# Moving five pieces of VectorE's routing work between the shared-expert blocks that run ahead of the experts

**Profiler page.** The page is one execution under the profiler, slowest core; times in us unless marked ns, Lnnn a source line. Parts: engine busy times, 40 slices in busy tenths (PEclk is TensorE's granted clock), DMA queues, the critical chain, the costliest instruction groups (busy, mean ns, idle before and its releaser), DMA issues.

```text
span 1000.3 us, 25270 instructions
## 1 busy us (share of the span) xinstructions
PE 975.2 (97%) x8054; PEld 798.4 (80%) x8054; DVE 562.6 (56%) x1411; ACT 509.3 (51%) x1250; POOL 545.3 (55%) x513
## 2 busy tenths in 40 slices
PE   9998999999999999999999999999999999999986
PEld 4665666688887888888788878788888887888865
DVE  4998687745544455554545545444454554445776
ACT  3776354355454554554445545444554554544556
POOL 4554027758633238624864025086898860885881
PEclk9999999999999999999999999999999999999999
DMA  6959024364442333353334214229864881895683
GB/s 228 247 139 179 1 60 131 92 180 130 154 118 77 104 90 97 97 170 99 101 96 143 48 48 132 54 53 195 116 96 81 127 120 44 124 133 83 96 163 109
DMA packets 168050, 113.85 MB, mean 114 GB/s; under 512 B 113596, under 2 KB 160191, under 8 KB 166848
## 3 DMA queue, kind: packets, MB, share of 16 engines
q0 software_dynamic: 29808, 58.37, 27.9%
q1 hardware_dynamic: 115888, 33.15, 15.8%
q10 hardware_dynamic: 22304, 21.76, 6.4%
HBM read 47.09 MB, written 43.12 MB: 90 GB/s over the span
## 4 chain that ended last, share of the span: by engine, by line
PE 79%; POOL 6%; DVE 6%; issue 3%; DMA 3%; ACT 1%; SPq 1%; ACTq 0%; DVEq 0%; POOLq 0%
PE psA L1063 49%; PE psB L1094 19%; PE psA L1011 5%; POOL y_sum L754 3%; POOL rows_by_place L690 2%; DMA rows_by_place<-y_rows,place 2%; PE psB L1097 2%; DVE g_lo L1495 1%; PE psC L1045 1%; PE psA L1094 1%; SPq L516 1%; DVE g_hi L1495 1%; DVE psC L1485 1%; PE psB L1024 1%; DMA y_sum<-rows_by_place,place 1%
## 5 line engine op out<-in xcount | busy, mean ns | idle before, releaser
L869 ACT ACTIVATE sil<-psA 128x256 f32<-128x256 f32 (+1 forms) x456 | 178.8, 399 | 287.3 <-PE psA L1063 266.9
L1485 DVE SCALAR_TENSOR_TENSOR g<-psA,sil 128x256 f32<-128x256 f32 (+1 forms) x160 | 71.9, 450 | 307.0 <-ACT sil L869 306.5
L754 POOL DMA_INDIRECT y_sum<-rows_by_place,place x128 | 200.1, 1563 | 81.3 <-issue 37.7
L1063 PE MATMUL psA<-xb_odd,work 128*128 128x256 f16 x1980 | 221.1, 273 | 0.3 <-issue 0.2
L1063 PEld LDWEIGHTS psA<-xb_odd,work 128*128 128x128 f16 x1980 | 193.3, 98 | 23.7 <-issue 1.3
L1094 PE MATMUL psB<-work,g_hi 128*128 128x256 f16 x1260 | 211.4, 273 | 0.2
L1063 PE MATMUL psA<-xb,work 128*128 128x256 f16 x1782 | 199.0, 273 | 3.9 <-DMA row_weights<-rows_by_place 1.7
L1063 PEld LDWEIGHTS psA<-xb,work 128*128 128x128 f16 x1782 | 173.6, 98 | 26.1 <-issue 6.2
L1485 DVE SCALAR_TENSOR_TENSOR psC<-psA,sil 128x256 f32<-128x256 f32 (+3 forms) x296 | 133.1, 449 | 82.7 <-ACT sil L869 77.8
L1094 PE MATMUL psB<-work,g_lo 128*128 128x256 f16 x630 | 171.7, 273 | 0.0
L701 POOL DMA_INDIRECT rows_by_place<-y_rows,place x96 | 94.9, 988 | 136.6 <-DMA rows_by_place<-y_rows,place 121.8
(11 more groups left out here) (176 smaller groups left out, 1031.9 us busy)
## 6 DMA issues: line engine op xcount, KB each, us to landing
stage<-wpack POOLq DMA_DIRECT2D x9, 2176.0 KB, 9.0
rows_by_place<-eb ACTq DMA_DIRECT2D x57, 256.0 KB
work<-xT SPq DMA_DIRECT2D x7, 512.0 KB, 5.7
work<-half_beta SPq DMA_DIRECT2D x6, 512.0 KB, 4.7
work<-x_tok POOLq DMA_DIRECT2D x6, 512.0 KB, 6.9
rows_by_place<-eb ACTq DMA_DIRECT2D x6, 384.0 KB
rows_by_place<-zeros SPq DMA_DIRECT2D x1, 2112.0 KB, 13.1
rows_by_place<-y_rows,place POOLq DMA_INDIRECT x128, 2.5
```

The lines of the kernel that those rows point to most:

```text
L754: pool.indirect_dma_start(out=y_sum[:, n, :], out_offset=None, in_=xs, in_offset=bass.IndirectOffsetOnAxis(ap=place[:, k, n:n + 1], axis=0 ...
L869: act.activation(sil[r0:r0 + n, c % SLOTS, 0:T], psA[0:n, chunk_bank(c, T), 0:T], ACT.Silu, scale=1.0 / (XS * WS)).then_inc(silu_ready, 1)
L1063: last = pe.matmul(dst, W[:, ws, k, ci, :], xb[slot][:, KD * xs_ + k, 0:T], start=(k == 0 and n == 0), stop=(k == KD - 1 and n == 2))
L1485: dve.scalar_tensor_tensor(gated_rows(g, c, 0, n, T), src, 1.0 / (XS * WS), sil[r0:r0 + n, c % SLOTS, 0:T], ALU.mult, ALU.mult).then_inc(g ...
```

**Timings so far.**

| what | value |
|---|---|
| median of 3 runs | 1002.87 us (1002.38 to 1006.61) |
| the profiled execution | 1002.12 us, span 1000.3 us |
| PE busy | 975.2 us, 97% of the span |
| DVE busy | 562.6 us, 56% |
| ACT busy | 509.3 us, 51% |
| POOL busy | 545.3 us, 55% |
| granted TensorE clock | 0.999 |
| chain that ended last | PE 79%, POOL 6%, DVE 6%, issue 3%, DMA 3% |

**Reference program.**

```python
# x: (2, 2048, 256); E = 8 experts, K = 4 chosen, H = 682
x = layernorm(x + recurrence_layer(x, ...))
gate = einsum('bsd,ed->bse', x, Wg) + routing_bias
_, top_idx = top_k(gate, K)
mask = one_hot(top_idx, E).sum(-2)
weights = softmax(where(mask > 0, gate, -inf)) * mask
out = swiglu(x, Ws1, Ws2, Ws3)                      # shared expert, every row
h1 = einsum('bsd,ehd->ebsh', x, W1)
h2 = einsum('bsd,ehd->ebsh', x, W2)
eo = einsum('ebsh,edh->ebsd', sigmoid(h1) * h1 * h2, W3)
out = out + einsum('ebsd,bse->bsd', eo, weights)
return layernorm(x + out)
```

**Change tried.** Nothing is computed that was not computed before; five pieces change their place in the order of VectorE and TensorE.

- Block 0: `choose` (a replacing of the chosen values, tile by tile) was done for 8 tiles beside chunk 1 and for the other 24 after the block. Now 20 of those 24 are done beside chunk 2, and 4 after the block.
- Block 1: the two matmuls of `ranks` were between TensorE's `up` and `down`; now they come after chunk 1 of `up`. `shift` moves from chunk 1 to chunk 0, `low_half(4, ...)` from chunks 2 and 3 to 1 and 2, and `count`, which reads what `ranks` made, from behind the block to chunk 3.
- Behind block 1: the first half of `largest_keys` moves from block 2's chunk 0 to ahead of `add_shared(1)`.
- Block 2: the second half of `largest_keys` and `places` move from chunk 1 to chunk 0, `weigh` from chunk 2 to chunk 1.

```diff
-            ffn_block(SH, 1, TL, early_slot(1), between=ranks)
+            ffn_block(SH, 1, TL, early_slot(1), beside=lambda c: ranks() if c == 1 else None)
@@ chosen_late
                 largest(EARLY_TILES, NT)
-                choose(EARLY_CHOSEN, NT)
+                choose(EARLY_TILES, NT)
@@ routed_beside
                     if g == 0 and c == 1:
                         chosen_early()
-                    elif g == 1 and c == 1:
+                    elif g == 0 and c == 2:
+                        choose(EARLY_CHOSEN, EARLY_TILES)
+                    elif g == 1 and c == 0:
                         shift()
-                    elif g == 1 and c in (2, 3):
-                        low_half(4, c - 2)
-                    elif g == 2 and c < 2:
-                        largest_keys(c * NT // 2, (c + 1) * NT // 2)
-                        if c == 1:
-                            places()
-                    elif g == 2 and c == 2:
+                    elif g == 1 and c in (1, 2):
+                        low_half(4, c - 1)
+                    elif g == 1 and c == 3:
+                        count()
+                    elif g == 2 and c == 0:
+                        largest_keys(NT // 2, NT)
+                        places()
+                    elif g == 2 and c == 1:
                         weigh()
@@
             chosen_late()
             add_shared(0, ahead_tiles(0))
             ffn_block(1, TL, beside=routed_beside(1))
-            count()
             place_keys()
+            largest_keys(0, NT // 2)
             add_shared(1, ahead_tiles(1))
```

**After the run.** The edit hardly moved the run time (-0.39%).

The kernel after takes 999.63 us (median of 20 runs, 997.06 to 1002.99) against 1003.19 us before (median of 20 runs, 999.84 to 1006.61). The ratio of the runs is 0.9961, with a 95% interval of 0.9951 to 0.9971: 3.6 us less by the medians, 2.9 to 4.9 us by the interval. The change is faster, by less than half a per cent. In the two profiled executions the granted TensorE clock was 0.999 before and 0.998 after, so the clock does not explain the shorter span.

The account below looks back on a forecast made before the run. TensorE, busy 97% of the span, was taken as the bound, so only its waits between 90 and 200 us could go: 1.5 + 1.7 + 0.3 = 3.5 us, 1002.9 - 3.5 = 999.4 us, range 997.2 to 1001.8.

Parts of the forecast that it names:

- 1.5 us up to block 2: Blocks 1 and 2: gain from the 1.67 us wait going while about 1 us of wait stays at block 2.
- 1.7 us ahead of the first expert: Before the first expert: TensorE's 1.7 us wait for the load of row weights goes.
- 0.3 us of small waits: Between 90 and 200 us: small TensorE waits go, adding 0.3 us to the sum.
- the wait of 1.67 us goes wholly: Chunk 1 of block 1: moving 20 of 24 tiles takes about 2.8 us from ahead of reading block 0's sums.
- a wait of about 1 us was kept: Chunk 1 of block 2: the 0.94 us wait stays about 1 us, as TensorE arrives 1.67 us earlier.
- The reason given: Block 1, chunk 3: count (2.55 us) holds back the rest of the block's products by nearly as much as it frees.
- The danger that was named: Block 1: count makes low halves late for down matmuls; with the shifted scatter meeting other work, 1004.4 us.
- starts about 4 us earlier: Scatter ahead of the experts: 1.5 us from earlier gains, the rest from one chunk earlier in block 2.
- move forward unchanged: After the stretch: the other scatters and the experts just move forward.

**Why the prediction was right.**

**The direction and the size hold.** Forecast were 999.4 us, in a range of 997.2 to 1001.8 us, from a kernel of 1002.9 us; measured were 999.63 against 1003.19 us. The change is faster because TensorE, which is busy 97% of the span, lost two waits ahead of the experts: 1.67 us at the second chunk of block 1, until VectorE had read the sums of block 0, and the wait of 1.74 us ahead of the first expert, of which 0.38 us stayed. From the start of block 1 to the first expert it needs 82.08 us instead of 85.35 us, 3.27 us less, where 3.5 us had been summed. By terms: 1.5 us up to block 2 were forecast and 1.53 measured, 1.7 us ahead of the first expert and 1.36 measured, 0.3 us of small waits and 0.38 measured. The time by the medians fell by 3.6 us; the 0.3 us between the two lie within the interval of 2.9 to 4.9 us.

**The sums of block 0 are read in time.** It was said that the wait of 1.67 us goes wholly, as 20 of 24 tiles of replacing (VectorE's marking of the chosen values) leave the place ahead of the reading. It went. With this piece moved alone the stretch took 83.30 us, 2.05 us less than before, and the time was 1001.03 us, ratio 0.9973 (0.9960 to 0.9986). In its new place the replacing of the 20 tiles takes 2.8 us and cost next to nothing: VectorE's next product in block 0 began at 105.75 instead of 105.63 us, and block 0 ended when it did. Besides the wait, block 1 itself was 0.16 us shorter.

**At block 2 a wait of about 1 us was kept, and 1.24 us were measured.** The reason given was that count, moved into block 1, holds that block back by nearly as much as it frees. That step was mis-sized: count (VectorE's sums of rows per expert, 2.5 us) holds the block back by 1.5 us and frees 1.0 us. With count put back behind block 1 the wait was 2.25 us and the stretch 82.99 us. The danger that was named, count making block 1 late for its own down matmuls, did not come: from the start of block 1 to that of block 2 TensorE took 16.18 us with count in the block and without it. The wait stays in spite of it because TensorE arrives 1.8 us earlier and because half of the keys (the search for the places of the rows), 1.19 us, now lie ahead of the sums. That the gain up to here came out at 1.53 us where 1.5 us were said is in part luck: the wait was 0.24 us longer than forecast, and the 0.16 us by which block 1 became shorter besides its wait had not been forecast.

**The row weights are in time.** The forecast was that the scatter, by which GpSimd writes the rows where the first expert reads them, starts about 4 us earlier, which covers the wait and TensorE's earlier arrival. It started at 138.50 instead of 142.35 us. With the places and weights of rows left where they were in block 2 and the rest of the change made, the scatter started at 141.23 us and TensorE waited 1.24 us for the row weights again, and 0.30 us for a product in block 2 (83.32 us for the stretch, ratio 0.9980, 0.9966 to 0.9995).

**One mechanism was not foreseen.** The load of the row weights was taken to move with the start of the scatter, 4 us. It moved by 7.0 us, from 196.33 to 189.36 us. The last three writes ahead of it had each begun during a pass of VectorE over staged weights and took 1.47 to 1.64 us instead of 1.0 us; 3.85 us earlier they get through just ahead of the first pass. That is 1.76 us of the 3.12 us by which the way from the first scatter to the load became shorter (53.98 us before, 50.86 us after); the rest lies in the scatters before them and in their landing. With only those passes moved later in the kernel before and nothing else changed, the writes fell to 1.00, 1.00 and 0.97 us and the load was issued 2.4 us earlier behind the first scatter.

The forecast of the time did not hang on this, by an estimate from the rows: TensorE comes to the first expert at 194.7 us, and the row weights, there at 198.2 us before (196.33 and 1.89 us to land), would have been there at 194.4 us by the earlier start alone. The room was only 0.3 us, so it was a near thing. The other way round, getting out of the passes' way might have done without the earlier weights. With block 2 left as it was the three writes took 1.24, 1.64 and 1.62 us; without these 1.5 us too many the row weights would have been there at about 195.1 us (194.86 and 1.75 us to land, less 1.5), and TensorE came at 195.5 us. With the replacing alone moved they would have come at 194.4 us, and TensorE at 194.5 us. These are estimates: no run has the passes out of the way and ready in time together with the scatters of these kernels. So the earlier start paid twice, by itself and by getting ahead of the passes, and how the gain of 1.36 us divides between the two stays open.

**The experts were said to move forward unchanged.** In the two profiles they lost part of it: from the first expert to the end took 801.9 us before and 802.9 us after. In the kernels with parts of the change the same stretch took 800.4 to 803.1 us, with no order by what was changed, and it was 805.0 us in the one with the passes moved. So it looks like the spread between executions (one trace of each kernel cannot show more), and 20 runs of each kernel show the gain in full. With everything but the replacing, 12 runs could not show the 1.44 us that its trace has ahead of the experts (medians of 1002.35 against 1003.62 us, but a ratio of 0.9999, 0.9982 to 1.0016); that stays open.

**What to carry to other kernels.**

Where one engine is busy 97% of the span, list its waits in the stretch that a change touches, and price the change by those alone: five pieces were moved here, and 3.3 us came of it. A piece moved from behind a block into it frees only what the engine had idle behind it in that block (1.0 of 2.5 us here); a piece moved to where the engine waits anyway costs next to nothing there (20 tiles of replacing delayed the next product by 0.1 us). When two waits follow each other, the second one goes only if what it waits for advances by its own length plus all that is won ahead of it: with the replacing alone moved, scatter and TensorE both came 1.8 us earlier, the first expert began 2.05 us earlier, and the wait of 1.7 us for the row weights stayed at 1.5 us. And a chain of transfers does not simply shift: ask which work of other engines it meets at its new time.

**What the runs showed of the hardware.**

**A scatter issued by GpSimd is slower when it begins during an operation of VectorE with both inputs in SBUF.** It took 1.47 to 1.64 us when it began during a pass of 0.88 us over `stage` and `work`, and 0.97 to 1.00 us without, in the run where only the passes were moved. What it took longer was what was left of the pass, less about 0.12 us: 0.64 us more when it began 0.11 us into the pass, 0.47 us when 0.29 us into it, 0.22 us when 0.53 us into it (this one in the trace with the replacing alone). The smaller delays on the way are of the same kind: in the kernel before, a scatter that began 0.19 us into VectorE's low half of `y_rows` (0.68 us, both inputs in SBUF) took 1.33 us instead of 0.96, and one that began 0.14 us into a low half `g_lo<-g,g_hi` (0.55 us) took 1.24 us. One that began 0.02 us into a product with an input in PSUM (`psC<-psA,sil`, 0.57 us) took 0.96 us. Only the passes were moved by a run; the others are coincidences in time.

The delayed scatters also keep in step: 1.64 us and a gap of 0.30 us are 1.94 us, and the passes come every 1.95 us, so that one collision brings the next.

The Trainium skill, in SBUF — State Buffer, section "SBUF: two separate sides", says that VectorE and GpSimd share a pair of ports as an exclusive lock, which an operation of VectorE takes in a 2-port mode, or with two inputs in SBUF against an operation of GpSimd that reads SBUF, and that whichever starts first holds it for its whole instruction. The same section of the Trainium skill says that GpSimd writes the descriptors of the DMAs it issues, and cannot write them while VectorE runs an operation in a 2-port mode. The traces agree that a scatter is held until such a pass is nearly over. They do not show the reverse for a pass: the scatter that began at 181.79 us, 0.03 us ahead of a pass, took 0.97 us, and the pass took 0.89 us, so neither was held. What of the scatter is held, its reading or its descriptors, no run here shows.

**It goes the other way too.** In the kernel after, early among the experts, VectorE's low half with both inputs in SBUF took 2.35 us where GpSimd was making a subtraction of its own, and 0.43 us on the same shape with the same inputs just before; one with an input in PSUM took 0.41 us (timeline, DVE and POOL):

```profile
220.54 0.43 DVE L1495 TENSOR_TENSOR g_lo<-g,g_hi 128x256 f16<-128x256 f32 x1
...
224.10 2.35 DVE L1495 TENSOR_TENSOR g_lo<-g,g_hi 128x256 f16<-128x256 f32 x1
...
224.62 1.53 POOL L617 TENSOR_TENSOR work<-stage,work 128x704 f16<-128x704 f32 x1
...
233.68 0.41 DVE L1495 TENSOR_TENSOR g_lo<-psC,g_hi 128x256 f16<-128x256 f32 x1
```

The low half began first, while a scatter of GpSimd was still running (223.56 to 224.59 us), and ended 0.30 us behind the subtraction. TensorE waited 0.65 us for it in this execution. In the kernel before no such wait lies between 200 and 260 us; its longest low half there took 1.61 us and also ended 0.29 us behind a subtraction. No run moved these. That these meetings fall differently in each execution may be part of the spread of 6 us between runs of one kernel; no run here separates it.

**A stop of TensorE costs a little more than the idle time that the profile gives for it.** From the first matmul of block 1 to that of block 2 the four kernels without the wait in block 1 took 16.18 us, and the kernels with it 16.34 us besides the wait (18.01 - 1.67 in the kernel before): 0.16 us more. The rows show where it comes from: 12 matmuls of 384 columns count as 2.11 us when TensorE stops behind them, but 24 in a row count as 4.06 us, so where it does not stop the next one begins 1.95 us after the first of the 12, 0.16 us ahead of the end from which the idle time is counted.
